# Shift rows written directly with a later transposition, and a reordered lead, in a Flamingo-style attention and expert pipeline on eight cores

## Chip, cores and metric

The kernel runs on 8 cores of one Trainium2 chip. Each core takes 4 of the 32 batches and works alone, with its own copy of the weights. The metric is the device time in microseconds of the slowest core.

## What is computed

Per batch, `x` has 100 tokens of width 128 and the context `ctx_768` has 1444 rows of width 96. Two layers follow one another:

```python
x = x + tanh(g_xattn[0]) * attention0(layernorm(x), ctx)      # 16 heads of 8, keys and values from ctx
x = x + tanh(g_ffn[0])   * experts_attn(layernorm(x))         # 16 gated experts, causal attention over 100 tokens
x = x + tanh(g_xattn[1]) * attention1(layernorm(x), ctx)
x = x + tanh(g_ffn[1])   * moe(layernorm(x))                  # 8 experts, top 2, and a shared one
# attention: q = x@Wq+bq, k = ctx@Wk+bk, v = ctx@Wv+bv; softmax(q k^T / sqrt(8)) v; @Wo + bo
```

All is float32. The softmax subtracts the maximum of each row of scores.

## The kernel before

**Passes and steps.** A core has 8 attention passes j (4 batches, 2 layers). `STEPS` run from -2 to 8. Step s holds the main work of pass s: 48 units (`UNITS`, slots s = 0 to 47), each a pair of score products (line 1171, a K = 99 bf16 product), an exponential on ScalarE (line 734) and, in runs of four, 16 products with the values (line 1185). In the same slots lies the work of other passes: keys K, tokens X and queries Q of pass s+2 (`prep`), values V, maxima M and the transposition T of pass s+1 (`coming`), the end O, A, W of pass s-1, and the two feed-forward parts (F*, R*). Steps -2 and -1 have no main work and are called the lead.

**The maxima.** To subtract an upper bound of each score row, the kernel forms all scores once more in fp32r: 13 tiles of queries by three thirds of the keys, 39 products named M0 to M38 (or N for the first 12, made one step earlier in slots 39 to 47; passes from 2 on have those). Thirds are taken in the order DIFF, PLAIN, BASE (`THIRD_OF`). The DIFF third is a difference of keys (`k_r`, line 813); ScalarE applies a ReLU to its product (line 714), VectorE reduces PLAIN (line 829) and adds BASE to the ReLU and reduces (line 833). After M38 VectorE reduces to `mmax` (line 837, semaphore `m_ready`). T transposes `mmax` on TensorE (line 1082), VectorE splits it into three bf16 parts `mT` (`shifts`, lines 847 to 851, semaphore `m_split`), and SP writes them by way of DRAM (`mscr`) into three rows of `Qp`, the stationary side of the scores (`shift_rows`, lines 541 to 548). The first score of a step waits for it (`shift_in`, line 1164).

**Slots and order.** `OTHERS`, `M_START`, `M_END`, `T_AT` and `N_START` say in which slot each piece stands; `place` changes this for the lead, for step 0 (keys later by `THIRD_LATER`) and step 6. Every engine's program walks the same slots in order, so what waits holds everything behind it on that engine. All pieces but the scores and the values share four PSUM banks in turn (`NSLOT`, `TURN`): a piece waits on TensorE (`fill`, line 1057) until the piece four before it has been read. `early(j)` is the number of products of pass j made a step early; for pass 0 it is 12, so N0 to N11 stand in step -2.

**Small chains.** VectorE's layer norms, query parts (`query_parts`, lines 863 to 868), gating and routing are generators; `advance(PACE)` runs two of their instructions after each slot, one from the list of the queries and one from that of the tokens. The gating ends in `rw` (line 912), behind which GpSimd scales the tokens to `xs` (line 631) in four parts; FT0 to FT3 transpose them (line 1109).

**Keys.** ScalarE brings the keys from PSUM to `k32` (line 666), VectorE writes `k_r` (lines 813, 816) and the high bf16 part (line 817), GpSimd makes the two lower parts (lines 589 to 594) and spreads the queries into `Qm` (line 605). SP writes the parts to DRAM and packs them into `Kp`. ScalarE enters step -1 with a wait for the broadcast rows of biases and gates (`rows_in`, line 725) and two table functions. `keep_clock` issues products that nobody uses, ahead of some waits.

## Time and profile before

| | |
|---|---|
| Median of 3 runs | 494.81 us (492.8 to 495.87) |
| Profiled execution | 495.7 us, span of its slowest core 493.7 us |
| Spans of the 8 cores | 486.5 to 493.7 us |
| Granted clock, by core | 0.955 to 0.975 of full speed |
| TensorE busy | 445.5 us (90%) |
| VectorE busy | 327.8 us (66%) |
| ScalarE busy | 306.3 us (62%) |
| GpSimd busy | 154.8 us (31%) |
| DMA, 16 engines | 34.5% of their time in the main queue |

The profile is of core 2, the slowest. Busy time is the time that an engine's instructions cover; an idle time is put down to what released the instruction behind it. First scores of steps 0 to 7 start at 41.65, 88.53, 135.23, 189.20, 242.23, 296.17, 344.91 and about 386 us; the expert part runs from 410 us to the end.

### The profile page before, as it was taken

To read this page: it belongs to the slowest core of one execution; us is meant where nothing else is said; L and a number is where in the kernel's file an instruction comes from. 1 tells how busy PE (TensorE), PEld (TensorE's weight loads), DVE (VectorE), ACT (ScalarE), POOL (GpSimd) and SP (SyncE) were. 2 spreads that over 40 slices of the span, in tenths; PEclk is the share of its full clock that TensorE was granted. 3 is DMA by queue.
4 is the path that set the end of the run, shared out by engine and by line. 5 is a ranking of instruction groups with operands and counts; after the bars stand their busy time and mean duration, and the time that the engine had idled before them with its cause. 6 is when DMAs were issued, how large, how long until landed. Compare 5 with 4: busy or idle time off the path is not lost. (4 is left out here: it accounts for less than half of the span.)

```text
span 493.7 us, 14090 instructions; the slowest of 8 cores (486.5 to 493.7 us)
## 1 busy us (share of the span) xinstructions
PE 445.5 (90%) x5334; PEld 333.3 (68%) x5334; DVE 327.8 (66%) x977; ACT 306.3 (62%) x695; POOL 154.8 (31%) x151
## 2 busy tenths in 40 slices
PE   6798997989898989898998989899989889999996
PEld 4356765657686768676876768676666558887774
DVE  4997776778738683779558873869744315696563
ACT  3446785858646766667666864688858693473331
POOL 2906464252308060433225240703000040253410
PEclk9897997979899989999999989999989799999999
DMA  7449984570072203620182007220743900000000
GB/s 169 96 123 210 275 185 116 117 182 3 13 154 50 93 6 70 141 93 2 34 182 91 3 11 158 51 91 15 174 133 113 307 13 1 1 1 1 1 0 19
DMA packets 21539, 43.17 MB, mean 87 GB/s; under 512 B 5977, under 2 KB 9785, under 8 KB 21345
## 3 DMA queue, kind: packets, MB, share of 16 engines
q1 hardware_dynamic: 21473, 42.27, 34.5%
q8 instruction: 44, 0.72, 0.6%
q14 instruction: 22, 0.18, 0.1%
HBM read 32.04 MB, written 10.08 MB: 85 GB/s over the span
## 5 line engine op out<-in xcount | busy, mean ns | idle before, releaser
L734 ACT ACTIVATE probs<-scores 128x400 f32<-128x400 f32 (+1 forms) x384 | 177.9, 507 | 76.4 <-PE scores L1171 75.0
L1078 PE MATMUL slot<-k_r,Qm 128*128 128x480 f32 (+1 forms) x312 | 139.8, 485 | 6.6 <-DVE k_r L813 3.1
L1171 PE MATMUL scores<-Qp,Kp 99*128 99x200 bf16 (+1 forms) x768 | 125.7, 261 | 3.9 <-ACT probs L734 3.5
L829 DVE TENSOR_REDUCE mx<-slot 128x1 f32<-128x484 f32 x104 | 68.4, 658 | 52.6 <-PE slot L1078 52.4
L1171 PEld LDWEIGHTS scores<-Qp,Kp 99*128 99x128 bf16 (+1 forms) x768 | 60.9, 106 | 50.3 <-issue 21.4
L1185 PE MATMUL o_ps<-probs,V 128*9 128x100 f32 (+1 forms) x3072 | 88.2, 258 | 1.8 <-issue 1.8
L1185 PEld LDWEIGHTS o_ps<-probs,V 128*9 128x9 f32 (+1 forms) x3072 | 64.0, 93 | 20.8 <-issue 9.3
L1078 PEld LDWEIGHTS slot<-k_r,Qm 128*128 128x128 f32 x312 | 60.5, 204 | 18.4 <-DVE mx L833 6.8
L833 DVE CUSTOM_DVE_ANT_0 over<-slot,over 128x480 f32<-128x480 f32 x104 | 67.6, 650 | 6.9 <-PE slot L1078 6.4
L714 ACT ACTIVATE over<-slot 128x480 f32<-128x480 f32 x104 | 59.9, 576 | 11.3 <-PE slot L1078 11.1
L589 POOL TENSOR_TENSOR key_space<-key_space 128x480 f32<-128x480 f32 (+1 forms) x24 | 26.7, 1111 | 109.1 <-DVE key_space L817 109.1
L605 POOL TENSOR_TENSOR Qm<-q,columns 128x400 fp32r<-128x400 f32 x32 | 27.5, 880 | 93.1 <-DVE q L860 93.1
L1343 ACT ACTIVATE silu<-clip 128x400 f32<-128x400 f32 x33 | 17.7, 536 | 25.0 <-DVE clip L1391 24.9
L1069 PE MATMUL slot<-wkv,ctx 96*128 96x128 f32 (+1 forms) x192 | 30.8, 286 | 0.4 <-DVE mx L829 0.4
L1069 PEld LDWEIGHTS slot<-wkv,ctx 96*128 96x128 f32 (+1 forms) x192 | 28.1, 193 | 3.4 <-issue 1.5
L594 POOL TENSOR_TENSOR key_space<-key_space 128x480 bf16<-128x480 f32 (+1 forms) x24 | 28.2, 1173 | 1.9
L676 ACT ACTIVATE V<-slot 128x256 f32<-128x256 f32 (+1 forms) x48 | 18.8, 394 | 15.2 <-PE slot L1069 15.1
L1306 PE MATMUL y_ps<-hT,key_space 128*128 128x400 f32 x64 | 27.0, 508 | 0.0
L591 POOL TENSOR_TENSOR key_space<-key_space 128x480 bf16<-128x480 f32 (+1 forms) x24 | 26.8, 1116 | 0.0
L1064 PE MATMUL slot<-ctx,wkv 96*128 96x480 f32 (+1 forms) x48 | 25.7, 622 | 1.1 <-DMA ctx<-in_ctxT 1.1
L666 ACT ACTIVATE key_space<-slot,columns 128x480 f32<-128x480 f32 (+1 forms) x24 | 15.9, 662 | 11.9 <-PE slot L1064 11.8
L1404 DVE TENSOR_TENSOR hT<-silu,up_ps 128x400 f32<-128x400 f32 x29 | 16.5, 568 | 9.7 <-PE up_ps L1220 9.6
(243 smaller groups left out, 626.3 us busy)
## 6 DMA issues: line engine op xcount, KB each, us to landing
Kp<-kscr SPq DMA_DIRECT2D x42, 361.0 KB, 7.9
kscr<-key_space SPq DMA_DIRECT2D x7, 1083.0 KB, 4.7
expert_space<-in_f_wgu SPq DMA_DIRECT2D x1, 3072.0 KB, 15.2
Qp<-qscr SPq DMA_DIRECT2D x48, 50.0 KB, 2.5
ctx<-in_ctxT SPq DMA_DIRECT2D x4, 541.5 KB, 8.9
expert_space<-in_f_w SPq DMA_DIRECT2D x1, 2048.0 KB, 15.7
Kp<-kscr SPq DMA_DIRECT2D x6, 240.0 KB, 4.9
expert_space<-in_f_wgu SPq DMA_DIRECT2D x1, 1024.0 KB, 12.9
```

The source lines that it names most:

```text
L591: nc.gpsimd.tensor_tensor(ks[:, 1, third], k32[:, third], ks[:, 0, third], ALU.subtract).then_inc(k_res, 1)
L594: nc.gpsimd.tensor_tensor(ks[:, 2, third], kr[:, third], ks[:, 1, third], ALU.subtract).then_inc(k_split, 1)
L605: nc.gpsimd.tensor_tensor(dst, bm(q32[:], H // QM_PARTS), bc(heads_of[:, some], NQ), ALU.mult)\
L714: done = nc.scalar.activation(over[:, (MT * j + tile) % 2, :], src[:, 0:NPAIR], ACT.Relu)
L734: nc.scalar.activation(probs[0:w, n % NP_], scores[0:w, n % NE, 0:QW], ACT.Exp).then_inc(exped, 1)
L829: now_read(nc.vector.tensor_reduce(mx[:, 0, i:i + 1], src[:, 0:CUT[1]], AX.X, ALU.max), step, kind, n)
L833: now_read(nc.vector.tensor_tensor_reduce(more, src[:, 0:NPAIR], more, 1.0, -3.0e38, ALU.add, ALU.max, mx[:, 1, i:i + 1]), step, kind, n)
L1069: last = nc.tensor.matmul(slot[0:KW[t], c:c + D], ctx_sb[:, j % B, KS[t]:KS[t] + KW[t]], wv_sb[:, j // B, :], start=True, stop=True)
L1078: last = nc.tensor.matmul(slot[:, 0:CUT[part + 1] - CUT[part]], rounded(Qm[:, j % 2, cols(i // NTH, P)]), rounded(k_r[:, j % 2, CUT[part]: ...
L1171: last = nc.tensor.matmul(scores[0:KW[n], unit % NE, cols(a, 2 * NQ)], Kp[0:ROWS + SH, nb, g, KS[n]:KS[n] + KW[n]], Qp[0:ROWS + SH, nb, co ...
L1185: last = nc.tensor.matmul(o_ps[32 * a:32 * a + HD + 1, cols(q, NQ)], V[0:KW[n], j % 2, n, 4 * q + a, :], probs[0:KW[n], unit % NP_, cols(a ...
L1306: nc.tensor.matmul(y_ps[:, 0:TOK], sdn if e == E else wdn[:, e, c, :], hT[:, k % NB, :], start=(k == 0), stop=(k == NC - 1)).then_inc(down ...
```

## The change

Shift rows: `mscr` and the wait for it are gone; SP issues three transfers, each from one part of `mT` straight into its row of `Qp`. T stands in slot 42 for 38 and M products spread to slot 37 for 33.

The lead: `early(0)` is 0, so all 39 products of pass 0 stand in step -1. Batch 1's tokens are loaded as the fourth transfer and normalised at the very start; its X, and V0 to V3 of pass 0, stand in slot 0 of step -1, ahead of the products; behind them come T, Q, K0, K1, K2, V4, V5. For passes 0 and 1 GpSimd parts the queries (`part_queries`) behind the first third of the keys, for later ones VectorE still does. For pass 0 the key difference is formed from PSUM, and ScalarE's instruction on that third is waited for by `k_first`. The square sums of the expert directions, their clearing and their inverse root come at other slots; the layer norm of the queries waits for the old tokens only ahead of its last instruction; `f0_w` (2 MB of expert weights) is loaded behind the packing of step 1 and not behind the contexts; step 0's keys stand two slots later.

```diff
...
 def early(j):
-    return 0 if j == 1 else 12
+    return 0 if j <= 1 else 12
...
 NSLOT = 4
-M_START, M_END, T_AT, N_START = 0, 33, 38, 39
+M_START, M_END, T_AT, N_START = 0, 37, 42, 39
 K_SPLIT_AT = (6, 9, 12)
...
 FIRST_SPLIT_AT = (3, 4, 5)
-LEAD_T, LEAD_M, THIRD_LATER = 28, 27, 18
-LEAD_AT = {"T": 0, "K": 1, "V": 1, "X": 14, "Q": 15}
+LEAD_T, LEAD_M, THIRD_LATER = 28, 27, 20
+LEAD_AT = {("T", 0): 28, ("X", 0): 0, ("Q", 0): 29, ("K", 0): 30, ("K", 1): 31, ("K", 2): 33,
+           ("V", 0): 0, ("V", 1): 0, ("V", 2): 0, ("V", 3): 0, ("V", 4): 35, ("V", 5): 35}
 SOONER = 38
...
     if step == STEPS[1] and kind == "M":
-        return at * LEAD_M // 48
-    if step == STEPS[1] and kind in LEAD_AT:
-        return LEAD_T + LEAD_AT[kind] + 2 * i + (kind == "V")
+        return 1 + i * (LEAD_M - 1) // MAXES
+    if step == STEPS[1]:
+        return LEAD_AT.get((kind, i), at)
     return at + THIRD_LATER if step == STEPS[2] and kind == "K" else at
...
     if step == STEPS[1]:
-        return LEAD_T + LEAD_AT["K"] + 2 * i + 1
+        return LEAD_AT["K", i] + 1
     return K_SPLIT_AT[i] + (THIRD_LATER if step == STEPS[2] else 0)
...
-def layer_norm(nc, linked, x, out, work, again=False):
+def layer_norm(nc, linked, x, out, work, again=False, before_out=None):
...
     yield from inverse_root(nc, linked, rstd[:], var[:], bits[:], t[:])
+    if before_out is not None:
+        before_out()
     return nc.vector.tensor_scalar(out, x, mv[:, 0:1], rstd[:, 0:1], ALU.subtract, ALU.mult)
...
     k32, kr, ks = env["k32"], env["kr"], env["ks"]
-    kscr, qscr, mscr = env["scr"]
+    kscr, qscr = env["scr"]
     sem = env["sem"]
...
         qx_ok, q_split, q_out, qm_ok = (sem(n) for n in ("qx_ok", "q_split", "q_out", "qm_ok"))
-        m_ready, m_split, m_out = (sem(n) for n in ("m_ready", "m_split", "m_out"))
+        m_ready, m_split = (sem(n) for n in ("m_ready", "m_split"))
         scored, exped, pv_done, o_evac, heads_ok = (
...
         ones_bf, ones_in = mixT.bitcast(BF16)[0:SH, 0:NK], sem("ones_in")
-        first_in, ones_ok = sem("first_in"), sem("ones_ok")
+        first_in, ones_ok, x1_in, k_first, q_step = (sem(n) for n in ("first_in", "ones_ok", "x1_in", "k_first", "q_step"))
         q_clear, x0_in, columns_in, wk0_in, wq0_in = (
...
                 sp.dma_start(wkv_flat[:, 0:D], wkv_dram[:, 0:D]).then_inc(wk0_in, 16)
+                sp.dma_start(x_sb[:, D:2 * D], ap["x"][1]).then_inc(x1_in, 16)
                 sp.dma_start(ctx_sb[:, 0, :], ap["ctxT"][0:DC, :]).then_inc(ctx_in[0], 16)
...
                     sp.dma_start(wkv_flat[:, D:], wkv_dram[:, D:]).then_inc(w_in, 16)
-                    sp.dma_start(x_sb[:, D:].rearrange("q (b d) -> q b d", b=B - 1), ap["x"][1:B].rearrange("b q d -> q b d")).then_inc(x_in, 16)
+                    sp.dma_start(x_sb[:, 2 * D:].rearrange("q (b d) -> q b d", b=B - 2), ap["x"][2:B].rearrange("b q d -> q b d")).then_inc(x_in, 16)
                     sp.dma_start(wqo_sb[:, 1], ap["wqo"][:, 1]).then_inc(w_in, 16)
...
                     load_context(3)
-                    sp.dma_start(env["f0_w"], ap["f0_w"]).then_inc(experts_in, 16)
...
                     nb = j % 2
-                    if j >= 2:
-                        sp.wait_ge(shift_in[nb], 16 * (j // 2))
                     sp.wait_ge(m_split, j + 1)
-                    sp.dma_start(mscr[nb].rearrange("t (m p) -> m t p", p=P), mT[:]).then_inc(m_out, 16)
-                    sp.wait_ge(m_out, 16 * (j + 1))
-                    sp.dma_start(Qp[ROWS:ROWS + SH, nb, :], mscr[nb]).then_inc(shift_in[nb], 16)
+                    for t in range(SH):
+                        sp.dma_start(Qp[ROWS + t:ROWS + t + 1, nb, :], mT[:, t, :]).then_inc(shift_in[nb], 16)
...
                         pack(coming(step))
+                        if step == STEPS[3]:
+                            sp.dma_start(env["f0_w"], ap["f0_w"]).then_inc(experts_in, 16)
                         if step == STEPS[-3]:
...
+                def part_queries(j):
+
+                    if j >= 1:
+                        pool.wait_ge(q_out, 32 * j)
+                    nc.gpsimd.tensor_copy(qs[:, 0, :], q32[:]).then_inc(q_step, 1)
+                    pool.wait_ge(q_step, 3 * j + 1)
+                    nc.gpsimd.tensor_tensor(qr[:], q32[:], qs[:, 0, :], ALU.subtract).then_inc(q_step, 1)
+                    pool.wait_ge(q_step, 3 * j + 2)
+                    nc.gpsimd.tensor_copy(qs[:, 1, :], qr[:]).then_inc(q_step, 1)
+                    pool.wait_ge(q_step, 3 * j + 3)
+                    nc.gpsimd.tensor_tensor(qs[:, 2, :], qr[:], qs[:, 1, :], ALU.subtract).then_inc(q_split, 1)
+
                 def spread_and_split(step, j):
...
                             split_third(j, n)
+                        if n == 0:
+                            part_queries(j)
...
                             act.wait_ge(k_split, NTH * j)
-                            act.wait_ge(k_round, NTH * j - 2)
+                            act.wait_ge(k_round, NTH * (j - 1))
+                            wait_read(act, STEPS[0], "K", THIRD_OF[DIFF])
                         wait_full(act, step, kind, i)
...
                                                     ACT.Identity, bias=bk_sb[:, j // B:j // B + 1])
-                        if j == 0 and i != THIRD_OF[DIFF]:
+                        if j == 0 and i == THIRD_OF[DIFF]:
+                            done.then_inc(k_first, 1)
+                            done = None
+                        elif j == 0:
                             done = nc.scalar.activation(rounded(k_r[:, 0, CUT[i]:CUT[i + 1]]), src[:, 0:CUT[i + 1] - CUT[i]],
...
                     j = prep(step)
-                    wait_read(dve, step, "K", i)
+                    if j == 0 and i == THIRD_OF[DIFF]:
+                        dve.wait_ge(k_first, 1)
+                    else:
+                        wait_read(dve, step, "K", i)
                     if i == 0 and j >= 1:
...
                     third = slice(CUT[i], CUT[i + 1])
-                    if i == THIRD_OF[DIFF]:
+                    if j == 0 and i == THIRD_OF[DIFF]:
+                        src = slot_of(step, "K", i)[:, 0:NPAIR]
+                        now_read(nc.vector.scalar_tensor_tensor(rounded(k_r[:, 0, third]), src, bk_sb[:, 0:1], k32[:, CUT[1]:CUT[2]],
+                                                                ALU.add, ALU.subtract), step, "K", i)
+                    elif i == THIRD_OF[DIFF]:
                         nc.vector.tensor_tensor(rounded(k_r[:, j % 2, third]), k32[:, third], k32[:, CUT[1]:CUT[2]],
...
                     if j >= 1:
-                        dve.wait_ge(m_out, 16 * j)
+                        dve.wait_ge(shift_in[(j - 1) % 2], 16 * SH * ((j - 1) // 2 + 1))
                     link(nc.vector.tensor_scalar_mul(mT[:, 0, :], mps, -1.0))
...
                     j = prep(step)
-                    if j >= 1:
-                        wait_read(dve, step - 1, "X")
-                    last = yield from layer_norm(nc, linked, x_sb[:, cols(j % B, D)], xq[:], lnq_work)
+
+                    def old_tokens_read():
+                        if j >= 1:
+                            wait_read(dve, step - 1, "X")
+
+                    last = yield from layer_norm(nc, linked, x_sb[:, cols(j % B, D)], xq[:], lnq_work, before_out=old_tokens_read)
                     last.then_inc(qx_ok, 1)
...
                         queries(step)
-                        begin("parts", query_parts(step))
+                        if prep(step) >= 2:
+                            begin("parts", query_parts(step))
                     elif kind == "O":
...
                 finish("queries")
+                dve.wait_ge(x1_in, 16)
+                begin("queries", normalise_queries(STEPS[1]))
+                finish("queries")
                 dve.wait_ge(columns_in, 16)
+                nc.vector.tensor_tensor(ssq[:], sim_n, sim_n, ALU.mult).then_inc(sim_sq, 1)
                 for step in STEPS:
...
                     for s in range(UNITS):
-                        if s == LEAD_T and step == STEPS[1]:
-                            nc.vector.tensor_tensor(ssq[:], sim_n, sim_n, ALU.mult).then_inc(sim_sq, 1)
-                        if s == LEAD_T + 9 and step == STEPS[1]:
+                        if s == LEAD_T + 1 and step == STEPS[1]:
                             begin("directions", direction_norms())
-                        if s == LN_AT and main(step) == 0:
+                        if s == 1 and main(step) == 1:
                             begin("directions", normalise_directions())
...
                             begin("weights", route_batch(step))
-                        if s == (LEAD_T + 3 if step == STEPS[1] else LNQ_AT) and prep(step) is not None and step > STEPS[0]:
+                        if s == LNQ_AT and prep(step) is not None and step > STEPS[1]:
                             begin("queries", normalise_queries(step))
...
                         pe.wait_ge(qm_ok, QM_PARTS * j + -(-min((i // NTH + 1) * P, MROWS) // (MROWS // QM_PARTS)))
-                        if j == 0 and part != THIRD_OF[DIFF]:
+                        if j == 0:
                             wait_read(pe, STEPS[0], "K", part)
                         else:
-                            pe.wait_ge(k_round, NTH * j + part - 1)
+                            pe.wait_ge(k_round, NTH * (j - 1) + part + 1)
                         last = nc.tensor.matmul(slot[:, 0:CUT[part + 1] - CUT[part]], rounded(Qm[:, j % 2, cols(i // NTH, P)]),
...
                             pe.wait_ge(pack_in[nb], packed(j))
-                        pe.wait_ge(shift_in[nb], 16 * (j // 2 + 1))
+                        pe.wait_ge(shift_in[nb], 16 * SH * (j // 2 + 1))
                     if s == FIRST_THIRD and j == 0:
...
                             fill(step, kind, i)
-                        if step == STEPS[1] and s == LEAD_T + 8:
+                        if step == STEPS[1] and s == 1:
                             pe.wait_ge(sim_sq, 1)
...
                 "wdn": key_space[:, 0:E * FC * D].rearrange("p (e a d) -> p e a d", e=E, a=FC)}
-        env["scr"] = (nc.dram_tensor("kscr", (2, 3, P, NK_ROW), BF16).ap(), nc.dram_tensor("qscr", (2, PARTS, 2 * HD, MROWS), BF16).ap(),
-                      nc.dram_tensor("mscr", (2, SH, MPAD), BF16).ap())
+        env["scr"] = (nc.dram_tensor("kscr", (2, 3, P, NK_ROW), BF16).ap(), nc.dram_tensor("qscr", (2, PARTS, 2 * HD, MROWS), BF16).ap())
...
```

## Rows read from the trace of the kernel before

**Rows 1.** Table of waits of core 2: waiter, releaser: us, times, longest.
```profile
PE slot L1082 <- DVE mmax L837: 11.0, 6, 3.0
```

**Rows 2.** Timeline of TensorE, step tails: start us, us, what [idle before].
```profile
78.68 0.37 PE L1082 MATMUL slot<-ident,mmax 128*13 128x128 f32 x1 [2.96 <-DVE mmax L837]
...
83.44 1.13 PE L1078 MATMUL slot<-k_r,Qm 128*128 128x484 f32 x2
...
232.72 0.27 PE L1082 MATMUL slot<-ident,mmax 128*13 128x128 f32 x1 [1.91 <-DVE mmax L837]
...
236.17 1.05 PE L1078 MATMUL slot<-k_r,Qm 128*128 128x484 f32 x2 [0.27 <-DVE mx L829]
...
242.23 0.34 PE L1171 MATMUL scores<-Qp,Kp 99*128 99x200 bf16 x2
...
285.74 0.34 PE L1082 MATMUL slot<-ident,mmax 128*13 128x128 f32 x1 [1.91 <-DVE mmax L837]
...
290.21 0.68 PE L1078 MATMUL slot<-k_r,Qm 128*128 128x484 f32 x2
...
337.12 0.27 PE L1082 MATMUL slot<-ident,mmax 128*13 128x128 f32 x1
...
339.74 0.68 PE L1078 MATMUL slot<-k_r,Qm 128*128 128x484 f32 x2
...
344.91 0.34 PE L1171 MATMUL scores<-Qp,Kp 99*128 99x200 bf16 x2
```

**Rows 3.** Busy time by stage: length, PE, PEld, DVE, ACT, POOL, clock, DMA, GB/s.
```profile
189.20:242.20 53.00, 48.35 (x676) 37.60 (x672) 36.91 (x120) 35.49 (x84) 17.61 (x17) 1.00 0.31 73
...
78.00:85.00 7.00, 6.32 (x54) 4.38 (x58) 3.65 (x12) 3.26 (x7) 1.51 (x2) 0.54 0.47 125
...
178.00:184.00 6.00, 5.01 (x51) 3.92 (x52) 4.75 (x15) 2.58 (x7) 4.11 (x5) 0.72 0.02 4
```

**Rows 4.** Timeline of all engines, tail of step 2.
```profile
177.97 0.65 DVE L833 CUSTOM_DVE_ANT_0 over<-slot,over 128x480 f32<-128x480 f32 x1
...
179.64 4.08 POOL L631 TENSOR_TENSOR expert_space<-fxn,rw 100x512 f32<-100x512 f32 x4 [1.62 <-DVE rw L912]
...
181.97 0.87 PE L1109 MATMUL slot<-ident,expert_space 100*128 100x100 f32 x4
```

**Rows 5.** Timeline of SP's DMA issues, tail of step 2.
```profile
181.89 0.33 SPq L546 DMA_DIRECT2D mscr<-mT  x1
183.24 0.23 SPq L548 DMA_DIRECT2D Qp<-mscr  x1
```

**Rows 6.** Instructions on `mT`: ns min/median/max, first and last start.
```profile
L850 DVE CAST mT<-mr x8: 214/442/669, 33.7 to 373.1; 13x128 bf16<-13x128 f32 x8
L851 DVE TENSOR_TENSOR mT<-mr,mT x8: 278/760/1030, 34.0 to 373.4; 13x128 bf16<-13x128 f32 x8
```

**Rows 7.** Instructions on `Qp`: landing of the transfers that touch it.
```profile
DMA to landing us min/median/max: 2.1/2.5/5.9
```

**Rows 8.** Timeline of TensorE in the lead and behind it.
```profile
16.22 15.12 PE L1078 MATMUL slot<-k_r,Qm 128*128 128x480 f32 x39 [3.07 <-DVE k_r L813]
...
32.79 0.28 PE L1082 MATMUL slot<-ident,mmax 128*13 128x128 f32 x1 [0.43 <-DVE mmax L837]
...
42.38 1.14 PE L1078 MATMUL slot<-k_r,Qm 128*128 128x480 f32 x2 [0.18 <-issue]
```

**Rows 9.** The load of the rows: SP's issue, and us from issue to landing.
```profile
6.36 0.47 SPq L480 DMA_DIRECT2D rows<-in_rows  x1
...
rows<-in_rows SPq DMA_DIRECT2D x1, 266.0 KB, 10.7
```

**Rows 10.** Three lines, whole span: ns min/median/max, first and last start.
```profile
L676 ACT ACTIVATE V<-slot x48: 376/385/440, 34.6 to 370.1; 128x256 f32<-128x256 f32 x40, 82x256 f32<-82x256 f32 x8
...
L813 DVE TENSOR_TENSOR k_r<-key_space x8: 653/1444/1574, 14.5 to 315.3; 128x480 fp32r<-128x480 f32 x8
...
L817 DVE CAST key_space<-key_space x24: 397/403/1316, 11.7 to 316.7; 128x480 bf16<-128x480 f32 x16, 128x484 bf16<-128x484 f32 x8
```

## Prediction

> **What bounds the kernel now.** I read the granted clock by core first, then the table of waits, then busy time by stage, and last the timelines of the places that these named. Steps 0 to 5 are bound by TensorE, which is busy for 48.35 of 53.0 us in step 3, while VectorE is busy for 36.91 and ScalarE for 35.49 [rows 3]. So nearly every wait of TensorE is time. The largest kind in the table of waits is the transposition of the maxima (`T`, line 1082), which waits for VectorE's reduction `mmax` 11.0 us in six places [rows 1]. The timeline shows them: 2.96 us at the tail of step 0, 1.91 us in steps 3 and 4 (steps 1 and 2 show 1.90 and 1.94), 0.43 in the lead, nothing in step 5 [rows 2]. Steps 0 to 4 hold 10.6 us of it.
>
> Why is `mmax` late? The last product M38 stands in slot 33, T in slot 38. Slots 34 to 37 hold only scores and values, so TensorE passes them fast, while VectorE still has the gating chain, four query parts and two maxima, some of them slowed by GpSimd. In step 2 the last maximum starts only at 177.97 [rows 4]. The same wait costs twice: the clock falls behind it. In 78 to 85 us the granted clock is 0.54, in 178 to 184 it is 0.72 [rows 3], between the levels 1.2 and 2.4 GHz. From T to the pair N4, N5 step 4 takes 290.21 - 285.74 = 4.47 us with a low clock behind T, step 3 takes 236.17 - 232.72 = 3.45 us without one; step 0 needs 83.44 - 78.68 = 4.76 us where step 5, equally without `FT` transposes, needs 339.74 - 337.12 = 2.62 [rows 2]. The price is 1.0 us in steps 1, 2 and 4 and 2.1 in step 0: 5.1 in all.
>
> **Later T and M (steps 0 to 5).** M38 moves to slot 37, T to 42. The gap is five slots again, but the new gap holds six products N0 to N5 and the first FT: in step 3 that work fills the 236.17 + 1.05 - 232.72 = 4.5 us behind the old T [rows 2], so TensorE reaches T that much later against VectorE, more than any wait of [rows 2]. Before T, the ring of four product banks is what can hold TensorE: N2 needs M37 read, the user behind it M38. VectorE's work up to the weights `rw` (slot 34) shrinks by what is moved behind it, M37 and M38: two passes of 0.65 us [rows 4]. By that count N2 is just in time and FT0 is late by a few tenths. I take -10.6 us for the waits. For the clock I take 3.5 of the 5.1 us, bounds 0 and 5.1: the dips sit behind these waits, but step 3 had the wait and no dip, so a dip needs more than the wait, and may come elsewhere.
>
> **Direct shift rows.** Removed is one of two transfers in a row and the wait between them: from the issue of the first to that of the second 183.24 - 181.89 = 1.35 us [rows 5]. Added are two issues; one costs SP 0.33 us [rows 5], so the third leaves 0.66 after the first. On the path now: from N5 (237.2, behind 236.17 + 1.05) to the next step's first score at 242.23 are 5.0 us in step 3, in step 5 from 340.4 to 344.91, 4.5 us [rows 2]. Into this must fit: VectorE finishing N5, 0.65 to 1.3; four shift instructions, the last two 0.214 to 0.669 and 0.278 to 1.03 [rows 6], the first two about 0.55 together, so 1.0 to 2.3; two further issues 0.66; a landing. No direct transfer into Qp of this form is in the trace. The nearest row is `mscr<-mT`, the same 39 pieces out of the same tile in 1.35 us from issue [rows 5]; from above, the transfers into Qp land in 2.1 to 5.9 us [rows 7]. With 1.35 the sum is 3.7 to 5.6 us: between nothing and 0.6 us of wait where FT stands, up to 1.1 in steps 0 and 5. Behind that wait on TensorE stands the whole next step. Together with the FT0 tenths I take 0.5 us for each of six boundaries, +3.0, bounds 0 and 6. Step 6 has T at slot 33, fifteen ahead of its end, and hides it.
>
> The Trainium skill, "DMA: Bandwidth & Descriptors", in its fixed-cost section puts about 2.0 us on every transfer, most of it the receipt of the write, HBM being the slowest target. The row gives 1.35 for a write to DRAM, below that figure. By the page one boundary would wait 0.65 us longer, 3.9 in all.
>
> **The lead.** Four edits. (a) Batch 1's tokens are loaded and normalised early: its LN, X and Q leave the place between T and the first score. The early LN falls between VectorE's own first LN and Q0, where it waits for TensorE. The load stands ahead of the context's and moves every later issue of SP by about 0.5 us. (b) V0 to V3 and X go ahead of the products, into a wait of 3.07 us that TensorE has there [rows 8]. (c) The key difference from PSUM, and query parts on GpSimd: four instructions and the contended `k_r` leave VectorE's way. In contention that `k_r` takes 1.44 us (median) against 0.65 [rows 10]. (d) T then Q, three K, two V.
>
> But all products move from step -2 to step -1, and ScalarE enters step -1 with a wait for `rows_in` (line 725) that the change leaves alone. Now four products stand ahead of it; then nothing does. The rows are issued at 6.36 and land 10.7 us later [rows 9], at 17.1; with the issue before them 17.6. Behind that wait on ScalarE stand the copies of V1, V0, V2, V3, 0.385 us each [rows 10], and with them the banks that X and M0 need. After two table functions and two copies M0 starts at about 18.7 where it started at 16.22 [rows 8]. So what (c) gives is lost, and T comes near 35.2 where it came at 32.79 [rows 8].
>
> From T to M0 of step 0 are 42.38 - 32.79 = 9.6 us now [rows 8]. Then: T itself 0.3; shifts 1.1 [rows 6]; Q and the clearing of `o_ps`, which I count as copies with a wait, 1.0 together; four key copies of 0.4 and the difference of 0.65 [rows 10]. Uncontended it ends 4.7 us behind T. But GpSimd already spreads queries and splits keys beside them. With two copies at 1.3 and the difference at 1.5 [rows 10] it is 7.3. I take 6.2, between them: M0 at 41.4, gain 1.0 us, with a gain of 2.5 and a loss of 0.1 as bounds.
>
> The Trainium skill, "SBUF — State Buffer", on the shared port pair, calls it an exclusive lock held for the whole instruction between GpSimd and VectorE instructions with two SBUF inputs or in a two-port mode. The trace agrees where `k_r` has 0.65 and 1.44 us; by this rule alone the end is 7.3.
>
> **At nothing.** The move of `f0_w` (2 MB) behind the packing of step 1: its user is step 2's FQ, over 30 us later; in exchange step 0's transfers are freer. Two slots later for step 0's keys, `sim_sq` and directions: VectorE has 16 of 53 us free [rows 3]. Part 3 of Qm comes some 1.4 us later from GpSimd, yet M27 is moved back by more.
>
> **Sum.** Against the profiled execution's 495.7 us: -10.6 (waits at T), -3.5 (clock), +3.0 (boundaries), -1.0 (lead) = 483.6. That execution lies 0.9 us above the median of 494.8, which I leave in: 483.5.
>
> **Rivals.** *The wait moves to FT0.* FT0 needs the first quarter of `xs`. GpSimd starts it at 179.64 and takes a quarter of 4.08 us [rows 4], so it is there at 180.7, and FT0 ran at 181.97 [rows 4]. Without 1.9 us of wait and 1.0 of clock TensorE would be there at 179.0. If VectorE's order gives `rw` no earlier, 1.6 us return in each of steps 1 to 4, and some of the dips: 483.6 + 6.4 = 490. For it: GpSimd's start hangs on VectorE alone. Against: rw now stands ahead of M37 and M38. *VectorE is late everywhere.* The maxima spread more evenly but the chain is as long; banks fill, TensorE waits at N0 to N3 as it did at T, and clock dips stay: 491 to 495. Against: VectorE's 16 free us in step 3 [rows 3]. *The shift rows are late (slower).* If the three transfers land like the slowest into Qp, 5.9 us [rows 7] for 1.35, each of six boundaries waits 4 us more: 483.6 + 24 = 508. It decides from 1.9 us more at a boundary, that is a landing over 3.2 us from issue. Against: SP's queue is empty there and the pieces are few.
>
> **Chances.** The forecast 0.62, FT0 0.22, late everywhere 0.10, late shift rows 0.06. About 1% is what a measurement of this kernel can tell from no change, so 489.9 is the bound. Of FT0's chance 0.13 lies below it: faster 0.75, same 0.19, slower 0.06. Range: from 495.7 - 10.6 - 5.1 - 2.5 = 477.5 up to FT0's time, 491.
>
> **What would show it.** T without a wait in steps 0 to 4 and a clock near 1 behind it; the first score of a step within 1 us of the row transfers' landing; M0 of the lead near 18.7 behind ScalarE's `rows` functions; M0 of step 0 near 41.4. I am wrong if TensorE waits over 1 us at FT0 or N2, if the first score waits for `shift_in` by more than 1 us, or if M0 starts near 16.

## The result and the profile after

The changed kernel took 479.5 us (median of 4 executions), the kernel before beside it 495.25. The ratio is 0.9618, with a 95% interval of 0.9571 to 0.9665, which puts the time near 476 us. Two of the four executions (482.76 and 499.02 us) were in the chip's slower state, so the ratio rests on the other two, 475.07 and 476.25 us, while the profile is of the one at 482.76. Two later comparisons of the same kernel on other chips gave 0.9770 (0.9728 to 0.9813) and 0.9709 (0.9683 to 0.9735), so 483 and 480 us. The forecast was 483.5, a ratio of 0.977. The direction was right; the gain is 3.8% in the first comparison and 2.3% and 2.9% in the others, where I had said 2.3%. The first of them lies 1.5 us below my range, with an interval that reaches 478 us, just into it; the other two lie inside.

Length of each step by the first scores in the timelines, median over the eight cores, with the forecast for each:

| us | before | after | gained | forecast |
|---|---|---|---|---|
| start to first score | 41.1 | 39.8 | 1.3 | 1.0 |
| step 0 | 46.2 | 46.2 | 0.0 | 3.9 |
| step 1 | 46.7 | 44.1 | 2.6 | 2.1 |
| steps 2, 3, 4 | 54.0, 53.9, 53.9 | 49.7 each | 12.7 | 5.6 |
| step 5 | 48.7 | 48.8 | -0.1 | -0.5 |
| step 6 and on | 146.3 | 144.8 | 1.5 | 0 |

Medians do not add up exactly: the median core's span fell by 16.5 us, from 489.2 to 472.7.

The forecasts of the last column are the terms of the sum put where they arise: step 0 has its wait of 2.96 us and 1.4 of the clock term less 0.5, steps 1, 2 and 4 each 1.9 and 0.7 less 0.5, step 3 1.9 less 0.5, since core 2 showed no dip there. They add up to my 12.1 us.

The spans by core of the changed kernel, two of eight lines; core 3 was the slowest of all, so the rows below are of core 2 unless they say otherwise.

```profile
core 2: 471.6 us, clock 0.982
core 3: 480.6 us, clock 0.954
```

Step 3 of core 2 in the view of busy time by stage, the counterpart of [rows 3]:

```profile
176.80:226.50 49.70, 48.30 (x673) 37.58 (x674) 36.03 (x119) 34.85 (x84) 17.15 (x17) 1.00 0.31 77
```

TensorE does the same 48.3 us of work. Its idle time fell from 53.0 - 48.35 = 4.65 us to 1.40. The timeline of TensorE at the tail of step 3 shows why; it answers to [rows 2]:

```profile
218.91 0.54 PE L1142 MATMUL slot<-ident,expert_space 100*128 100x100 f32 x4
...
219.40 0.46 PE L1111 MATMUL slot<-k_r,Qm 128*128 128x480 f32 x1
...
219.81 0.99 PE L1111 MATMUL slot<-k_r,Qm 128*128 128x484 f32 x2
220.64 0.27 PE L1115 MATMUL slot<-ident,mmax 128*13 128x128 f32 x1
...
226.47 0.33 PE L1204 MATMUL scores<-Qp,Kp 99*128 99x200 bf16 x2 [0.19 <-issue]
```

The transposition L1115 waits for nothing, FT (L1142) has run at 218.91 without a wait, and the first score of step 4 waits 0.19 us. But 1.9 us at the transposition is not all of the 3.25. The tables of waits of this one step give the rest. Before (core 2, 189.2 to 242.2 us):

```profile
PE slot L1082 <- DVE mmax L837: 1.9, 1, 1.9
PE slot L1139 <- DVE mx L829: 0.8, 1, 0.8
PE slot L1134 <- DVE mx L833: 0.7, 1, 0.7
PE slot L1096 <- DVE mx L833: 0.5, 1, 0.5
...
```

After (core 2, 176.8 to 226.5 us):

```profile
PE slot L1167 <- DVE mx L856: 0.5, 1, 0.5
PE scores L1204 <- issue: 0.4, 2, 0.2
PE slot L1162 <- DVE mx L860: 0.3, 1, 0.3
...
```

L1139 and L1134 before are L1167 and L1162 after: users of product banks that wait until VectorE has read a maximum. Their waits fell from 1.5 to 0.8 us, and the one at L1096 (0.5) went. The products now stand over 37 slots, not 33, and VectorE keeps up with them. The experiments below bear this out: on core 3 these three waits are 0.8, 0.8 and 0.5 us in each of steps 2 to 4 in the kernel before and in both runs with dense products, wherever T stands, and 0.5, 0.3 and none in the changed kernel, with the placement alone, and with spread products and T early.

The lead, on core 3's timeline, beside [rows 8]:

```profile
17.25 0.43 PE L1118 MATMUL slot<-ident,xq 100*128 100x100 f32 x1 [1.85 <-ACT V L696]
17.52 1.17 PE L1111 MATMUL slot<-k_r,Qm 128*128 128x480 f32 x2
...
34.71 0.28 PE L1115 MATMUL slot<-ident,mmax 128*13 128x128 f32 x1 [0.43 <-DVE mmax L864]
39.98 0.33 PE L1204 MATMUL scores<-Qp,Kp 99*128 99x200 bf16 x2 [0.96 <-DMA Qp<-mT]
41.10 1.14 PE L1111 MATMUL slot<-k_r,Qm 128*128 128x480 f32 x2 [0.79 <-DVE k_r L840]
```

M0 is later than before behind ScalarE's copies of V, T came at 34.7 (forecast 35.2), and M0 of step 0 at 41.1 (forecast 41.4).

What I did not foresee stands in step 0. TensorE, then GpSimd, on core 2:

```profile
73.87 1.15 PE L1111 MATMUL slot<-k_r,Qm 128*128 128x480 f32 x2 [2.84 <-issue]
```

```profile
71.87 1.09 POOL L596 TENSOR_TENSOR key_space<-key_space 128x480 bf16<-128x480 f32 x1
72.92 3.29 POOL L607 TENSOR_TENSOR Qm<-q,columns 128x400 fp32r<-128x400 f32 x4
```

N0 needs the first part of `Qm`, one of four in 3.29 us from 72.92, so it is there at 73.74; N0 starts at 73.87. All eight cores show this wait, at 2.84 or 2.85 us. The split of the keys, two slots later now, stands ahead of it on GpSimd. The clock is 0.68 in 75 to 82 us behind that wait:

```profile
75.00:82.00 7.00, 7.00 (x89) 5.21 (x89) 4.16 (x12) 4.08 (x9) 1.21 (x2) 0.68 0.28 103
```

Last, the shift rows: the instructions on `mT` and the new transfers (their columns are ns min/median/max), and SP's timeline in step 3.

```profile
L548 SPq DMA_DIRECT2D Qp<-mT x24: 733/795/892, 35.3 to 354.7; - x24
L877 DVE CAST mT<-mr x8: 214/214/217, 34.8 to 352.4; 13x128 bf16<-13x128 f32 x8
L878 DVE TENSOR_TENSOR mT<-mr,mT x8: 278/280/282, 35.0 to 352.7; 13x128 bf16<-13x128 f32 x8
```

```profile
222.80 2.48 SPq L548 DMA_DIRECT2D Qp<-mT  x3
```

One issue takes 0.8 us, not the 0.33 of [rows 5]. The four shift instructions take 1.05 us in all now: GpSimd no longer works beside them. Before (medians 442 and 760 ns [rows 6]), the long ones, 0.67 and 1.03 us, lay wholly beside an instruction of GpSimd, and those of 0.21 and 0.28 beside none.

### The profile page after: what moved, and what is told of

Read it like the earlier page. It is cut to its first block and busy times, and to the rows that moved or that the text cites. A ratio compares the mean times of both kernels' runs of the same rounds, so it can differ in the third digit from the quotient of the medians.

```text
span 480.6 us, 14106 instructions; the slowest of 8 cores (471.5 to 480.6 us)
## 1 busy us (share of the span) xinstructions
PE 442.7 (92%) x5334; PEld 332.1 (69%) x5334; DVE 318.9 (66%) x969; ACT 304.1 (63%) x695; POOL 155.8 (32%) x159
## 5 line engine op out<-in xcount | busy, mean ns | idle before, releaser
L1111 PE MATMUL slot<-k_r,Qm 128*128 128x480 f32 (+1 forms) x312 | 141.6, 488 | 6.6 <-issue 2.8
L1204 PEld LDWEIGHTS scores<-Qp,Kp 99*128 99x128 bf16 (+1 forms) x768 | 59.7, 106 | 56.7 <-issue 26.5
L856 DVE TENSOR_REDUCE mx<-slot 128x1 f32<-128x484 f32 x104 | 68.4, 658 | 43.9 <-PE slot L1111 43.2
L1218 PE MATMUL o_ps<-probs,V 128*9 128x100 f32 (+1 forms) x3072 | 87.1, 256 | 0.0
L1218 PEld LDWEIGHTS o_ps<-probs,V 128*9 128x9 f32 (+1 forms) x3072 | 63.4, 92 | 18.6 <-issue 8.8
L1437 DVE TENSOR_TENSOR hT<-silu,up_ps 128x400 f32<-128x400 f32 x29 | 16.5, 568 | 9.7 <-PE up_ps L1253 7.5
```

Of the source, the lines that this page charges most:

```text
L856: now_read(nc.vector.tensor_reduce(mx[:, 0, i:i + 1], src[:, 0:CUT[1]], AX.X, ALU.max), step, kind, n)
L1111: last = nc.tensor.matmul(slot[:, 0:CUT[part + 1] - CUT[part]], rounded(Qm[:, j % 2, cols(i // NTH, P)]), rounded(k_r[:, j % 2, CUT[part]: ...
L1204: last = nc.tensor.matmul(scores[0:KW[n], unit % NE, cols(a, 2 * NQ)], Kp[0:ROWS + SH, nb, g, KS[n]:KS[n] + KW[n]], Qp[0:ROWS + SH, nb, co ...
L1218: last = nc.tensor.matmul(o_ps[32 * a:32 * a + HD + 1, cols(q, NQ)], V[0:KW[n], j % 2, n, 4 * q + a, :], probs[0:KW[n], unit % NP_, cols(a ...
```

## The experiments

Each is timed against the kernel before; steps are medians over the cores, read as above. My theory: the placement of T and the products carries the gain. Rivals: the lead or the direct rows carry part of it; the clock alone does; T later is enough without spreading the products.

**The placement alone**, in the kernel before, twice.

```diff
-M_START, M_END, T_AT, N_START = 0, 33, 38, 39
+M_START, M_END, T_AT, N_START = 0, 37, 42, 39
```

> The kernel before with M_END 37 and T_AT 42 alone; shift rows still go by way of DRAM, the lead is the old one. Theory (the placement carries the gain, the direct rows none: SP issues three of them in 2.49 us against 1.35 us from issue to issue of the old pair): ratio to before 0.960 to 0.970, no wait at T in steps 0 to 4, and the first score of a step waits 0.3 to 1 us less than in the changed kernel. Rival (the later T needs the direct rows): the first score of every step waits over 1.5 us for shift_in, a ratio of 0.975 to 0.985.

> The kernel before with the later transposition and the evenly spread products alone, again. It gave 0.9666. Theory (the placement is the whole gain, the direct rows cost something in some executions): 0.962 to 0.969, no first score waits over 1 us, and it is at or under the changed kernel's ratio of the same chip. Rival (the lead and the rows pay): it is 0.3 to 0.6% above the changed kernel's.

Measured: 0.9666 (0.9615 to 0.9717), and on another chip 0.9713 (0.9680 to 0.9746). The second lies above its expected 0.962 to 0.969; there the changed kernel itself gave 0.9709. Steps 0 to 5 were 44.6, 42.9, 49.4, 50.0, 49.4, 48.2 us. One line of numbers gives all of the gain; beside it the rest of the change adds nothing that can be measured. The lead comes out sooner (first score 39.8 against 40.9 here) and step 0 gives it back.

**The changed kernel with the old placement** (the diff above reversed, in the changed kernel).

> The changed kernel with M_END 33 and T_AT 38 as before; direct rows and new lead stay. Theory: the waits at T return (about 1.9 us in each of steps 1 to 4, 3 us in step 0) with a lower clock behind them: ratio to before 0.990 to 1.000. Rival (lead and direct rows carry a part of the gain): 0.975 to 0.985.

Measured: 0.9960 (0.9939 to 0.9982), so beside the old placement the rest of the change is worth 0.4%, some 2 us. Steps 2 to 4 were 53.9, 53.0 and 53.8 us. The table of waits of core 2 has the wait again, 10.3 us for the 11.0 of [rows 1]:

```profile
PE slot L1115 <- DVE mmax L864: 10.3, 6, 2.3
```

**T late, the products as dense as before** (changed kernel).

```diff
-M_START, M_END, T_AT, N_START = 0, 37, 42, 39
+M_START, M_END, T_AT, N_START = 0, 33, 42, 39
```

> The changed kernel with its products as dense as before (M_END 33) and T in slot 42. Theory A (two gains: the late T takes 1.9 us of wait and its clock dip from each of steps 1 to 4, the even spread takes another 1.3 us of small waits at FM, FO and A): steps 1 to 4 near 51 us, ratio to before 0.970 to 0.977. Theory B (all of it is the late T): the ratio of the changed kernel, 0.962, within 0.003, and steps of 49.7 us.

Measured: 1.0061 (1.0023 to 1.0099), far from the 0.970 to 0.977 expected. My theory of that run, that T's place alone takes most of the wait away, fell. It is 1% slower than the old placement on the same chip (0.9960). Steps 2 to 4 were 53.0, 52.9 and 54.8 us, step 5 was 52.1. The wait only moved, to FT0, to N0 of step 0 and, on six of eight cores, to the first score of step 5, as the table of waits of core 3 and the timelines of TensorE and GpSimd show:

```profile
PE slot L1142 <- POOL expert_space L647: 5.8, 4, 1.7
PE scores L1204 <- issue: 5.2, 5, 2.2
...
PE slot L1111 <- issue: 4.0, 1, 4.0
```

```profile
184.30 0.53 PE L1142 MATMUL slot<-ident,expert_space 100*128 100x100 f32 x4 [1.43 <-POOL expert_space L647]
```

```profile
183.12 3.03 POOL L647 TENSOR_TENSOR expert_space<-fxn,rw 100x512 f32<-100x512 f32 x3 [1.61 <-DVE rw L939]
```

This is my rival of FT0: GpSimd cannot start before VectorE's `rw`, and TensorE is there first. It is real, and what keeps it out of the changed kernel is that M37 and M38 now stand behind `rw`.

**The products spread, T early** (changed kernel).

```diff
-M_START, M_END, T_AT, N_START = 0, 37, 42, 39
+M_START, M_END, T_AT, N_START = 0, 37, 38, 39
```

> The changed kernel with M_END 37 kept and T back in slot 38, one slot behind the last product. Theory (spread and late T need each other): T waits for mmax 2 to 3.5 us in each of steps 0 to 5, the small waits at FM and FO stay as low as in the changed kernel: ratio to before 0.985 to 0.995. Rival (the even spread alone carries the gain, T's place is of no account): no wait over 1 us at T, ratio 0.960 to 0.967.

Measured: 0.9835 (0.9801 to 0.9868), a little better than expected. Steps 2 to 4 were 51.8, 52.2 and 52.7 us, though the transposition waited longer than before the change, 12.5 us on core 2. So over steps 2 to 4, against the kernel before, spreading alone gives 1.7 us a step, T alone (the run above) 0.4, which step 5 takes away again, and both together 4.2, twice the sum of the two.

**TensorE kept busy in the wait** (kernel before): five products of the identity, which nothing reads, ahead of T's wait in steps 0 to 4, in T's own bank. They are extra work and leave nothing out.

```diff
                     elif kind == "T":
+                        if 0 <= step <= 4:
+                            for _ in range(5):
+                                nc.tensor.matmul(slot[:, 0:P], ident[:], ident[:], start=True, stop=True)
                         pe.wait_ge(m_ready, j + 1)
```

> The kernel before with five products that nobody uses (1.6 us at full clock) in T's own bank, ahead of the wait for mmax in steps 0 to 4. Theory (the idle time of TensorE brings the low clock behind it, at a price of about 5 us in all): no low clock in the 7 us behind T in steps 1 to 4, ratio to before 0.988 to 0.995. Rival (the clock falls by itself, or by the load of other stages): the dips stay, ratio 0.999 to 1.003.

Measured: 0.9860 (0.9834 to 0.9886), so 7 us, more than expected. Busy time by stage in the window that showed a clock of 0.54 in [rows 3]:

```profile
78.00:85.00 7.00, 5.93 (x92) 4.38 (x93) 5.35 (x16) 4.65 (x11) 1.99 (x3) 1.00 0.55 152
```

Nothing is taken off VectorE, yet steps 0 and 2 to 4 get 1.9 and 0.7 to 0.9 us shorter, with the clock at 1.00 where it was 0.54. With 0.5 us in step 1 that is 4.9 us in the steps whose waits were filled. I read it as the price of the dips behind these waits, where I had put 5.1 and taken 3.5. The profile shows another 3.1 us from step 6 on (143.2 us for 146.3), where this run changes nothing; why these come with it is not shown. The whole is about half of the 11 to 19 us that the change brings, for three lines.

**ScalarE's wait for the rows, behind eight slots of step -1** (changed kernel): my reading of the lead was that this wait eats what the new lead gives.

```diff
-                    if step == STEPS[1]:
-                        act.wait_ge(rows_in, 16)
...
                     for s in range(UNITS):
+                        if step == STEPS[1] and s == 8:
+                            act.wait_ge(rows_in, 16)
...
```

> The changed kernel, but ScalarE's wait for the rows and its two table functions stand in slot 8 of step -1, behind the copies of V and X and some products. Theory (this wait holds X and M0 back in the lead): M0 starts near 16 us and not 17.5 to 18.6, M0 of step 0 near 39, ratio to the changed kernel 0.995 to 0.998. Rival (the third key's copy or GpSimd's spreading of Qm holds the products anyway): M0 of step 0 stays within 0.5 us of 41.

Measured: 0.9702 (0.9663 to 0.9741). The reading held: the first score came at 37.3 us, 2.5 sooner. The time did not follow: step 0 took 47.4 us for 46.2, and step 4 51.4 for 49.7, the latter by a wait at the first score of step 5, on five of eight cores, that the last runs come back to. N0 of step 0 waits 2.84 us on every core here too. That GpSimd is what holds it there is my reading; this run does not show it.

**The keys of step 0 two slots sooner** (changed kernel), twice.

```diff
-LEAD_T, LEAD_M, THIRD_LATER = 28, 27, 20
+LEAD_T, LEAD_M, THIRD_LATER = 28, 27, 18
```

> The changed kernel with THIRD_LATER 18 for 20: step 0's keys two slots earlier. Theory (N0 in step 0 waits 2.84 us for GpSimd's first part of Qm, which stands behind the splitting of those keys): the wait at N0 falls by 1 to 2 us and so may its clock dip, ratio to the changed kernel 0.993 to 0.998, that is about 0.957 to before. Rival (GpSimd is late because of the queries, or VectorE is): the wait at N0 keeps 2.5 us or more and the time does not move.

> The changed kernel with THIRD_LATER 18 for 20 again (one undo). It gave 0.9686. Theory (this edit is worth nothing either way, the direct rows decide): its ratio is that of the changed kernel of the same chip, within 0.4%. Rival (the keys two slots sooner are what made the kernel with both undos fast): it is about 1% under the changed kernel.

Measured: 0.9686 (0.9652 to 0.9719) and 0.9705 (0.9671 to 0.9739), so the 0.957 expected first did not come. The wait at N0 is gone; on core 2 a smaller one for VectorE stands in its place:

```profile
71.86 0.48 PE L1111 MATMUL slot<-k_r,Qm 128*128 128x480 f32 x1 [1.24 <-DVE mx L860]
```

Step 0 falls to 44.8 and 43.5 us for 46.2, step 1 takes 45.3 and 44.5 for 44.1, and the whole is that of the changed kernel beside it (0.9709). Alone it is worth nothing that shows.

**The shift rows by way of DRAM again** (changed kernel), twice.

```diff
-                    for t in range(SH):
-                        sp.dma_start(Qp[ROWS + t:ROWS + t + 1, nb, :], mT[:, t, :]).then_inc(shift_in[nb], 16)
+                    sp.dma_start(mscr[nb].rearrange("t (m p) -> m t p", p=P), mT[:]).then_inc(m_out, 16)
+                    sp.wait_ge(m_out, 16 * (j + 1))
+                    sp.dma_start(Qp[ROWS:ROWS + SH, nb, :], mscr[nb]).then_inc(shift_in[nb], 16)
```

> The changed kernel with the shift rows by way of DRAM again, two transfers in a row for three direct ones. Theory (three issues of 0.8 us cost as much as the transfer they save): the first scores of steps 1, 2 and 6 wait as long or up to 1 us less, ratio to the changed kernel 0.995 to 1.001. Rival (direct rows gain, as the change's aim suggests): the first scores wait 1 us or more longer in every step, ratio 1.005 to 1.015.

> The changed kernel with the shift rows by way of mscr again (one undo). It gave 0.9643. Theory (direct rows cost): 0.960 to 0.968, under the changed kernel of the same chip where that shows the wait of 2 us, steps 4 at 49.4 us on all cores. Rival (no difference between the two ways): it is within 0.3% of the changed kernel.

Measured: 0.9643 (0.9610 to 0.9677) and 0.9655 (0.9614 to 0.9697), the second beside the changed kernel's 0.9709, with intervals that just overlap. Steps 2 to 5 are 49.4, 50.0, 49.4, 48.2 for 49.7, 49.7, 49.7, 48.8. The direct rows gain nothing. From the issue of the first transfer to that of the second it is 1.4 us (median of the cores) at most boundaries, and 2.1 to 2.3 at the end of step 3 (in the first run at the end of step 1 too). Even there, on core 3 of the second run, it is 2.29, less than the 2.49 of three direct issues:

```profile
224.05 0.31 SPq L549 DMA_DIRECT2D mscr<-mT  x1
226.34 0.24 SPq L551 DMA_DIRECT2D Qp<-mscr  x1
```

**The changed kernel again, and with both undone.** Its two further timings, and the version with the rows through DRAM and the sooner keys together.

> The changed kernel, unaltered, timed in more rounds beside the next run. If the gain is the placement and the rest of the change is worth nothing, its ratio lies in the interval that the placement alone gave (0.9615 to 0.9717), near 0.966. If the lead and the direct rows carry a part of their own, it stays at 0.962 and clearly under the placement alone. Its steps 2 to 4 stay at 49.7 us.

> The changed kernel a third time, on one chip with the next three. It gave 0.9618 and 0.9770 so far. In the second of these the first score of step 5 waited 2.0 to 2.4 us on five of eight cores, in the first 0.2 us on all. Theory (the direct shift rows bring that wait in some executions): the ratio lies between the two, 0.962 to 0.977, and goes with the number of cores that show the wait. Rival (the first timing was a lucky draw of clock dips): 0.972 to 0.980 without that wait.

> The changed kernel with two of its edits undone together: the shift rows go through mscr in two transfers again, and the keys of step 0 are due two slots sooner (THIRD_LATER 18 for 20). Theory (each edit at nothing or slightly against the kernel): steps 0 and 1 fall to 43 to 45 us as with the sooner keys, steps 2 to 4 stay at 49.4 to 50, the ratio is 0.960 to 0.966, at or under the changed kernel's. Rival (each of the two edits pays): both costs add up, steps 2 to 4 pass 50 us or the first score moves past 42 us, and the ratio passes 0.972.

Measured: the changed kernel 0.9770 (0.9728 to 0.9813) and 0.9709 (0.9683 to 0.9735). In the first of these five of eight cores, in the second three, have a new wait at the first score of step 5. Core 3, TensorE, then SP, then the stage behind the wait:

```profile
275.82 0.87 PE L1218 MATMUL o_ps<-probs,V 82*9 82x100 f32 x32
279.08 0.49 PE L1204 MATMUL scores<-Qp,Kp 99*128 99x200 bf16 x2 [2.38 <-issue]
```

```profile
273.20 2.49 SPq L548 DMA_DIRECT2D Qp<-mT  x3
275.79 2.48 SPq L542 DMA_DIRECT2D qscr<-qs  x2
```

```profile
279.08:285.00 5.92, 5.92 (x27) 5.54 (x28) 0.66 (x1) 1.47 (x3) 0.00 (x0) 0.50 0.24 57
```

The clock is 0.50 for 5.9 us behind it, and step 5 takes 51.7 us for 48.8: here a wait of 2.4 us costs 5. The dip is not sure to follow: on 5 of the 13 cores counted next, step 5 keeps its 48.8 or 48.9 us and only the wait is lost. In one profiled execution of each kernel, 13 of the 48 cores with direct rows, late T and spread products have this wait (1.8 to 2.5 us), none of the 40 with the rows through DRAM. With T late and the products dense, six of eight have it.

The table of waits names no releaser, but the DMA packets of the same trace show one. Each row goes in 13 packets of 256 B, each followed by one of 4 B. Packets of the third row, core 3 (276.25 to 276.60 us, then 277.82 to 277.865):

```profile
q8 instruction: 1, 0.02, 25.0%
q1 hardware_dynamic: 24, 0.00, 5.2%
```

```profile
q1 hardware_dynamic: 2, 0.00, 9.3%
```

Core 4, without the wait (275.58 to 275.76 us):

```profile
q1 hardware_dynamic: 26, 0.00, 11.0%
```

On core 3 twelve of the 13 pass, then a transfer of 16 KB on the queue named instruction runs from 276.44 us for 1.40 us, and the 13th packet starts as it ends. In all 19 cores with the wait the last packet starts within 0.02 us of the end of such a transfer, 1.2 to 1.3 us ahead of the score; in the 37 others with direct rows and late T it starts 0.4 us ahead of the score, with no such end before it. Through DRAM the last packet of the rows starts at least 0.67 us before that transfer does. By the queue's name this is the program's own code on its way in, and it holds up one packet of a row. SP's next two issues take 2.48 us there, where core 4 shows 1.34. The code comes at nearly the same point in every core, and tenths of a microsecond decide whether it is ahead of the row.

With both undone: 0.9625 (0.9583 to 0.9668), on the chip where the changed kernel gave 0.9770. Steps 0 to 5 were 43.9, 42.8, 49.4, 50.0, 49.4, 48.2, no core waits at that score, and the eight spans lie between 463.1 and 471.6 us:

```profile
core 6: 463.1 us, clock 0.992
core 7: 471.6 us, clock 0.975
```

This version, at 477.0 us, beats both kernels on that chip. Its ratio also lies below the placement alone (0.9666, 0.9713), though not on the same chip, so that last comparison is not settled.

## Why the prediction was right and where it failed

- **Waits at T, -10.6 us: right.** They are gone in steps 0 to 4, for the reason given. Placing them back returns 10.3 us of wait (0.4 of it in the lead), and placement alone gives the gain.
- **The step that failed: T's wait as the placement's only gain.** The term -10.6 counts T's row alone; I used the spread of the products only to ask whether N2 and FT0 would be late. In step 3 TensorE lost 3.25 us of idle time, 1.91 at T and 1.34 elsewhere, most of it at the bank users, and the run with T early and products spread gains 1.7 us a step by itself. Over steps 2 to 4 that is some 4 us left out of the sum. I had said that nearly every wait of TensorE is time, and then costed one row of that table.
- **Clock, -3.5 of 5.1 us: mis-sized.** The run that only fills the waits gives 4.9 us in steps 0 to 4, near the 5.1 that I then cut to 3.5. In steps 2 to 4 the changed kernel gains 12.7 us while TensorE's idle time falls from 13.2 to 4.3 (medians of the cores), which leaves 3.8 for the clock where I had 1.4. I read the dips on core 2, whose step 3 takes 53.0 us and has none. The median core takes 53.9 there, as in steps 2 and 4. One core's dips are a draw; the eight cores' medians were in the same trace.
- **"Two slots later ... at nothing": failed, step 0.** I named VectorE's 16 free us as cover and priced Qm's delay at 1.4 us, covered by M27's move. The user that is late is N0: it waits 2.84 us behind GpSimd, with a dip. Forecast gain of step 0 was 3.9 us, measured 0.0. The moved work was on GpSimd, and the user behind it there had to be named.
- **Boundaries, +3.0 us: size about right, its parts wrong.** The wait at the first score was 0.2 us at three boundaries and 0.4 at one, 1.4 and 1.0 at the ends of steps 0 and 5 (core 2), 3.3 in all; the 1.4 is over the 1 us that I had named as a sign of being wrong. Issues cost 0.8 us each, not 0.33, which alone adds 0.9 us; the four shift instructions took 1.05, at the low end of my 1.0 to 2.3, which pays for it. FT0's tenths did not come, and the landing was longer than I took. Against the way through DRAM with the same placement, which waits there too, the direct rows cost about 0.9 us over steps 2 to 5. In some executions the wait at step 5 comes on top, which the forecast did not have.
- **The landing, 1.35 us: too low.** In step 3 the third row's issue begins at 222.80 + 2 x 0.83 = 224.45 and the score starts at 226.47, 2.0 us later; over all cores and boundaries of this profile it is 1.9 to 2.1. The Trainium skill, "DMA: Bandwidth & Descriptors", on the fixed cost, has about 2.0 us for a transfer, a fit to transfers issued from GpSimd; SP issues these, and that figure, which I had set aside for the row, is nearer here.
- **Lead, -1.0 us: right.** M0 at 17.5 to 18.6 us over the cores (18.7), T at 34.7 (35.2), M0 of step 0 at 41.1 (41.4), the first score 1.3 us sooner, by ScalarE's wait for the rows as said.
- **Rivals.** FT0's wait is real, as the run with dense products shows, and did not come for the reason given against it. VectorE late everywhere and the late rows did not come as priced; of the late rows a smaller form came, on some cores, at one boundary: there the third row lands 3.6 to 4.2 us from its issue, behind the transfer of code.

In sum: too much in step 0 by 3.9 us, too little in steps 2 to 4 by 7.1, of which 4.7 is idle time and 2.4 the clock. The errors partly cancel, so that the later comparisons lie near the forecast is in part luck. Why the first lies below the range and they do not is not settled: the wait at step 5 lengthens some cores of the later ones, but the placement alone, which never has it, also differs by 0.5% between two chips (0.9666, 0.9713).

## What to carry to other kernels

When a late wait is moved, cost the whole table of waits of a step, not its first row: spreading the producers took away waits worth two thirds of the one that was moved, and moving that one without spreading them made the kernel 1% slower than leaving it. Work that is "moved two slots at nothing" needs the next user on the same engine named. And before a schedule is rebuilt, a few unused products in the wait tell in one run about how much of its price is the clock; read it in the steps that were filled.

## What was not expected of the hardware

- A direct transfer of one row from SBUF to SBUF keeps SP 0.73 to 0.89 us per issue, where the transfer of all three rows to DRAM keeps it 0.33 and the one back 0.23. Three direct issues (2.49 us) last longer than the first transfer to DRAM and the wait for it (1.4 us at most boundaries, 2.29 on core 3 at the end of step 3).
- Filling waits of 2 to 3 us with 5 unused products gives 7 us of 495, 4.9 of them in the steps with these waits.
- A wait of 2.4 us at one boundary comes on some cores and not on others in the same execution of the same program, and costs 5 us where the clock of 0.50 follows. It comes when a transfer of 16 KB of code stands ahead of the last of 39 small packets: one packet of 256 B then starts 0.8 to 1.5 us behind the one before it, and TensorE waits for it.
